# Session weights picked on chip by GpSimd, a two-layer stage in pairs of steps, and a new order of a convolution's products

## The chip, the cores and the metric

The kernel runs on one core of a Trainium2 chip. The metric is the device time of one execution in microseconds. Three runs of the kernel before took 442.81, 443.94 and 447.25 us; the median is 443.94.

## The reference, cut to what matters

The input x has 64 batches of 64 channels of 1024 time steps, in fp32. Two layers follow each other, each added to its input.

```
# layer 0: a long convolution along time, one kernel row K per channel
K = 2 * einsum('hn,hnl->hl', Ct, exp(dtA * arange(1024))).real
y = irfft(rfft(x, 2048) * rfft(K, 2048))[..., :1024] + x * D
x = x + y * (time < length1[batch])
# layer 1: a small network with weights chosen by the batch's session
W, b = W_sess[session[batch]], b_sess[session[batch]]      # 8 sessions, 64 x 128
h = gelu(einsum('bct,bch->bht', x * (channel < count[batch]), W) + b)
out = einsum('bht,hs->bst', h, W2) + b2
x = x + out * (time < length2[batch])
```

## The kernel before

**First stage: the convolution.** The channels are taken in 32 pairs, four pairs to a body, eight bodies (`PG`, `BODIES`). For a pair, the rows of 64 batches x 1024 steps of x lie in `xin`; TensorE transposes them into `ps_t` (L766). ScalarE copies them twice, to fp32 `xf` and to the rounded `xh` (L468, L469), and VectorE makes the remainder `xl` (L648). The kernel row of each channel, as a 128 x 1024 Toeplitz tile `wf`, is read from DRAM by SyncE (L264, `load_w`); ScalarE rounds it to `wh` (L485), VectorE makes `wl` (L684). TensorE then forms the products of the eight time chunks (`conv`, L790 to L825): for lags c below `SPLIT` = 5 three fast products (`wh` x `xh`, `wl` x `xh`, `wh` x `xl`, L813), for the lags 5 and 6 one fp32 product (L810), and for the diagonal's upper half one fp32 product with 64 columns (L822), which for channel 0 goes to one half of the partitions and for channel 1 to the other. VectorE evacuates each channel's result with its mask (`keep_y`, L689), GpSimd adds x (L420), and SyncE writes it to DRAM (`xcd`, L213, four DMAs per pair).

The kernel rows themselves are made in the same stage, four channels at a time (16 rounds): VectorE prepares angles (L241 to L245, L554, L556), ScalarE takes sines (L455, L458), VectorE makes factors (L632 to L638), TensorE multiplies (L773), VectorE adds the diagonal to `krow` (L643) and SyncE stores it to DRAM (`kr`, L268). A weight load of an even pair waits for that store (`k_stored`).

**What sets the order around the change.** Each engine's program is written out by hand and runs in order. SyncE's per pair k of a body: the weight load of pair k+2; the four output stores of pair k-1, each channel's after its `x_added`; for odd k the store of a round of kernel rows; then `load_weights` (L280), which for each of two batches reads a session number from `sids` into a register (L283) and loads 32 KB of `w_sess` to `wb` (L284). VectorE's per pair: angles (k even), `xl` of pair k+1, the first `wl`, factors (k even) or `krow` (k odd), the second `wl`, then the evacuation of pair k. GpSimd masks the weights of a body once, in the body after it (`mask_weights`, L407), ahead of its eight additions. TensorE in `conv`: the lag-0 products of both channels, the 64-column ones of both, then all the rest of channel 0 (and its `conv_done`), then all the rest of channel 1.

**The turn.** The last channel's result has the x added by VectorE (L731) and its two parts stored by SyncE and ScalarE; the remaining rows of pairs 0 and 1 are then read back (L209), and the second stage starts.

**Second stage: the two layers.** 32 pairs of batches, each in two halves of time: 64 steps. A step k is four matmuls `hidden` (L865, two batches on 64 rows each, with `wb`), two gelus on ScalarE (L526) into `hid`, which has two buffers, four matmuls `outputs` (L873, 64 columns each, with `w2_s`), a time mask (L739) and the evacuation `z` (L751) on VectorE, and the addition of `xc` on GpSimd (L432). TensorE goes `outputs(k)`, `hidden(k+2)`. `xc` holds four pairs of batches: SyncE loads pair q+4 (L352) and stores pair q (L356) once GpSimd has finished pair q. The matmul of each fp32 product shows in the trace as two records.

## Time and profile before

| what | value |
|---|---|
| median of three runs | 443.94 us (442.81 to 447.25) |
| the profiled execution | 445.15 us, span 443.2 us |
| TensorE busy | 409.1 us, 92% |
| VectorE, ScalarE, GpSimd busy | 323.4, 242.5, 185.7 us |
| ScalarE's rounding of weights waits for the weight load | 64.3 us |
| GpSimd's first-stage addition waits for VectorE (L420) | 154.1 us of idle, x63, mean 1323 ns |
| VectorE's evacuation (L689) | x64, mean 740 ns |
| DRAM read and written | 69.41 and 33.85 MB |
| chain that ended last, SyncE's queue and DMA | 30% and 21% of the span |

Times are microseconds, single instructions often nanoseconds. PE is TensorE's matmuls, PEld its weight loads, DVE is VectorE, ACT ScalarE, POOL GpSimd, and SPq and ACTq are the DMA issues of SyncE and ScalarE. L407 is line 407 of the kernel. Matmuls overlap in the pipe and their ends are modelled, so the distance between two starts says more than a duration. A group `x4` in a timeline is four instructions merged.

### The profile page before, as it was taken

To read this page: it belongs to the slowest core of one execution; us is meant where nothing else is said; L and a number is where in the kernel's file an instruction comes from. 1 tells how busy PE (TensorE), PEld (TensorE's weight loads), DVE (VectorE), ACT (ScalarE), POOL (GpSimd) and SP (SyncE) were. 2 spreads that over 40 slices of the span, in tenths; PEclk is the share of its full clock that TensorE was granted. 3 is DMA by queue.
4 is the path that set the end of the run, shared out by engine and by line. 5 is a ranking of instruction groups with operands and counts; after the bars stand their busy time and mean duration, and the time that the engine had idled before them with its cause. 6 is when DMAs were issued, how large, how long until landed. Compare 5 with 4: busy or idle time off the path is not lost.

```text
span 443.2 us, 7766 instructions
## 1 busy us (share of the span) xinstructions
PE 409.1 (92%) x2268; PEld 250.4 (57%) x2268; DVE 323.4 (73%) x541; ACT 242.5 (55%) x321; POOL 185.7 (42%) x160
## 2 busy tenths in 40 slices
PE   2199999999998999999999999988999999999995
PEld 1068788787776777867866887862222222222221
DVE  6859987787877967958959865451767777777775
ACT  4573853664654745636636544332665665665663
POOL 3203445225324334235224325240665665666654
PEclk9999999999999999999999999999999999999999
DMA  2389789999998899898988979965489889999883
GB/s 70 77 225 305 194 247 278 259 261 227 269 253 231 243 270 244 238 255 261 262 218 265 279 232 268 255 154 159 149 244 271 234 256 269 244 248 270 244 274 143
DMA packets 96380, 103.56 MB, mean 234 GB/s; under 512 B 10078, under 2 KB 79846, under 8 KB 96358
## 3 DMA queue, kind: packets, MB, share of 16 engines
q1 hardware_dynamic: 64214, 87.37, 69.5%
q10 hardware_dynamic: 32144, 15.92, 13.3%
q8 instruction: 11, 0.18, 0.2%
q14 instruction: 11, 0.09, 0.1%
HBM read 69.41 MB, written 33.85 MB: 233 GB/s over the span
## 4 chain that ended last, share of the span: by engine, by line
PE 31%; SPq 30%; DMA 21%; DVE 8%; issue 7%; ACT 2%; ACTq 0%; POOL 0%; DVEq 0%
SPq L213 19%; DMA kr<-krow 16%; PE ps_y L865 15%; PE ps_t L873 14%; SPq L284 4%; SPq L283 3%; DMA wf<-kr 3%; SPq L264 3%; DVE wl L684 1%; PE ps_y L813 1%; DVE yst L689 1%; DMA xc<-xcd 1%; DMA xcd<-yst 1%; ACT wh L485 1%; DMA ld<-in_L_cond_log_dt 1%
## 5 line engine op out<-in xcount | busy, mean ns | idle before, releaser
L420 POOL TENSOR_TENSOR yst<-yst,xin 128x512 f32<-128x512 f32 x63 | 82.3, 1323 | 154.1 <-DVE yst L689 154.1
L813 PE MATMUL ps_y<-wh,xh 128*128 128x384 f32 (+2 forms) x320 | 114.2, 357 | 4.7 <-DVE wl L684 4.0
L526 ACT ACTIVATE hid<-ps_y,cols 128x512 f32<-128x512 f32 x128 | 80.9, 685 | 65.0 <-PE ps_y L865 65.0
L432 POOL TENSOR_TENSOR z<-z,xc 128x512 f32<-128x512 f32 x63 | 80.0, 1270 | 61.3 <-DVE z L751 61.3
L684 DVE TENSOR_TENSOR wl<-wf,wh 128x896 fp32r<-128x896 f32 x64 | 70.4, 1103 | 46.5 <-ACT wh L485 46.4
L813 PE MATMUL ps_y<-wh,xl 128*128 128x384 f32 (+2 forms) x320 | 104.2, 326 | 0.0
L813 PE MATMUL ps_y<-wl,xh 128*128 128x384 f32 (+2 forms) x320 | 103.9, 325 | 0.0
L485 ACT CAST wh<-wf 128x896 fp32r<-128x896 f32 x64 | 58.5, 940 | 64.3 <-DMA wf<-kr 64.3
L813 PEld LDWEIGHTS ps_y<-wh,xh 128*128 128x128 f32 x320 | 60.1, 188 | 37.2 <-issue 28.9
L751 DVE SCALAR_TENSOR_TENSOR z<-ps_t,b_col,tmask 128x512 f32<-128x512 f32 x64 | 48.0, 750 | 42.8 <-PE ps_t L873 42.8
L865 PE MATMUL ps_y<-xc,wb 64*128 64x512 f32 x256 | 72.0, 640 | 1.5 <-DMA xc<-xcd 1.5
L873 PE MATMUL ps_t<-hid,w_s 128*64 128x512 f32 x256 | 69.0, 618 | 0.9 <-ACT hid L526 0.9
L468 ACT COPY xf<-ps_t 128x1024 f32<-128x1024 f32 x32 | 32.4, 1013 | 54.8 <-PE ps_t L766 42.2
L813 PEld LDWEIGHTS ps_y<-wh,xl 128*128 128x128 f32 x320 | 60.1, 188 | 2.8
L813 PEld LDWEIGHTS ps_y<-wl,xh 128*128 128x128 f32 x320 | 60.4, 189 | 1.2 <-issue 0.2
L689 DVE SCALAR_TENSOR_TENSOR yst<-duo_t,limit,ps_y 128x512 f32<-128x512 f16 x64 | 45.0, 740 | 6.4 <-PE ps_y L810 6.1
L739 DVE TENSOR_SCALAR tmask<-ps_k,cols 128x512 f16<-128x512 f32 x64 | 48.0, 751 | 2.2
L865 PEld LDWEIGHTS ps_y<-xc,wb 64*128 64x128 f32 x256 | 19.4, 184 | 53.0 <-ACT hid L526 50.3
L648 DVE TENSOR_TENSOR xl<-ps_t,xh 128x1024 fp32r<-128x1024 f32 x32 | 38.9, 1216 | 9.6 <-ACT xh L469 9.5
L766 PE MATMUL ps_t<-ident,xin 128*128 128x128 f32 x256 | 35.2, 283 | 8.2 <-DMA xin<-in_x 8.2
L873 PEld LDWEIGHTS ps_t<-hid,w_s 128*64 128x64 f32 x256 | 12.6, 134 | 49.6 <-ACT hid L526 48.8
L810 PE MATMUL ps_y<-wf,xf 128*128 128x128 f32 x256 | 38.8, 274 | 0.0
(123 smaller groups left out, 326.5 us busy)
## 6 DMA issues: line engine op xcount, KB each, us to landing
wf<-kr SPq DMA_DIRECT2D x31, 1024.0 KB, 7.1
xcd<-yst SPq DMA_DIRECT2D x127, 128.0 KB, 6.2
out<-z SPq DMA_DIRECT2D x31, 512.0 KB, 5.3
xc<-xcd SPq DMA_DIRECT2D x30, 512.0 KB, 4.4
xin<-in_x ACTq DMA_DIRECT2D x116, 128.0 KB, 6.4
wb<-in_L_cond_W_sess SPq DMA_DIRECT2D x64, 32.0 KB, 3.3
xin<-in_x SPq DMA_DIRECT2D x12, 128.0 KB, 3.2
wf<-kr SPq DMA_DIRECT2D x2, 512.0 KB, 4.9
```

The lines of the kernel that those rows point to most:

```text
L213: queue.dma_start(chunk_rows(xcd, q, h, g), yst[g * B:(g + 1) * B, k % 2, h]).then_inc(done, 16)
L420: nc.gpsimd.tensor_tensor(own, own, xin[:, k // 2, k % 2], ALU.add).then_inc(x_added, 1)
L432: nc.gpsimd.tensor_tensor(z[:, m % ZRING, half], z[:, m % ZRING, half], xc[:, m % PG, half], ALU.add).then_inc(out_done, 1)
L485: nc.scalar.copy(wh[:, k % 4, P:], wf[:, k % GROUP, P:]).then_inc(wh_done, 1)
L526: nc.scalar.activation(hid[:, k % 2, b, :], ps_h[:, k % 2, b, :], ACT.Gelu, bias=cols[:, k // 2, b:b + 1]).then_inc(hid_done, 1)
L684: nc.vector.tensor_tensor(wl[:, k % 4, P:], wf[:, k % GROUP, P:], wh[:, k % 4, P:], ALU.subtract).then_inc(wl_done, 1)
L689: nc.vector.scalar_tensor_tensor(yst[:, (k // 2) % 2, k % 2].rearrange("p m t -> p (m t)"), duo_t[:].rearrange("p m t -> p (m t)"), limit[ ...
L739: nc.vector.tensor_scalar(tmask[:, k % 2, :], ps_row[:, k % 2, :], cols[:, k // 2, 3:4], None, ALU.is_lt).then_inc(tmask_done, 1)
L751: nc.vector.scalar_tensor_tensor(z[:, m, half], ps_o[:, k % 2, :], b2_col[:], tmask[:, k % 2, :], ALU.add, ALU.mult).then_inc(z_done, 1)
L813: last = nc.tensor.matmul(dst, v[:, xs, h, cols], lags(w, (2 * k + h) % 4, c, duos), start=(c == 0 and t == 0), stop=False)
L865: last = nc.tensor.matmul(ps_h[:, k % 2, b, :], wb[own, q, :], xc[own, q % PG, half], start=True, stop=True)
L873: last = nc.tensor.matmul(ps_o[b * C:(b + 1) * C, k % 2, :], w2_s[:], hid[:, k % 2, b, :], start=True, stop=True)
```

## The change

The 64 weight loads of SyncE with their register loads are dropped. `w_sess` is loaded whole at the start, twice (once for each half of the partitions), into the new tile `ws`. GpSimd reads the session number into a register and multiplies the chosen 64 x 128 slice by the channel mask into `wb`, two such products per pair, after its addition of the pair's second channel; in the last body three pairs' worth in each of two gaps and two in the third. `hid` has four buffers and lies in the second half of `wf`. The second stage's TensorE order becomes `hidden` for both halves of pair q+1, then `outputs` for both halves of pair q. In `conv` the split products with lags 1 to 4 of both channels come right after the lag-0 ones, then the 64-column fp32 ones of both, then the lags 5 and 6 of channel 0 and of channel 1.

```diff
@@ -126,10 +126,11 @@
         yst = sb("yst", [P, 2, 2, DUOS, P])
 
         xc = sb("xc", [P, PG, T])
-        hid = sb("hid", [P, 2, 2, HALF])
+        hid = wf[:, 4:8].rearrange("p k (b t) -> p k b t", b=2)
         tmask = sb("tmask", [P, 2, HALF], F16)
         z = sb("z", [P, ZRING, T])
         wb = sb("wb", [P, PAIRS, HID])
+        ws = sb("ws", [P, SESS, HID])
 
         row_i = xc[:, PG - 1, :].bitcast(I32)
 
@@ -191,7 +192,7 @@
         y_last = sem("y_last")
         y_stored = [sem(f"y_stored{n}") for n in range(2)]
         xc_loaded = [sem(f"xc_loaded{n}") for n in range(PG)]
-        wb_loaded = sem("wb_loaded")
+        in_ws = sem("in_ws")
         wb_masked = sem("wb_masked")
         row_done = sem("row_done")
         mm1_done = sem("mm1_done")
@@ -276,13 +277,6 @@
             def store_y(i, k):
                 for h in range(2):
                     store_channel(i, k, h)
-
-            def load_weights(i, k):
-
-                for b in range(2):
-                    s = sp.value_load(sids[0:1, bass.ds(i * GROUP + (2 * k + b), 1)], min_val=0, max_val=SESS - 1)
-                    sp.dma_start(wb[b * C:(b + 1) * C, bass.ds(i * PG + k, 1), :].rearrange("c q n -> c (q n)"),
-                                 w_sess[bass.ds(s, 1)].rearrange("s c n -> (s c) n")).then_inc(wb_loaded, 16)
 
             def load_first_x(k):
                 for h in range(2):
@@ -312,6 +306,8 @@
             sp.dma_start(sids[:], sid.rearrange("(a b) -> a b", a=1)).then_inc(in_sids, 16)
             sp.dma_start(bs[:], b_sess).then_inc(in_late, 16)
             sp.dma_start(w2_s[:], w2).then_inc(in_late, 16)
+            for b in range(2):
+                sp.dma_start(ws[b * C:(b + 1) * C], w_sess.rearrange("s c n -> c s n")).then_inc(in_ws, 16)
             sp.dma_start(b2_col[:], bass.AP(b2.tensor, 0, [[0, 2], [1, C], [1, 1]])).then_inc(in_late, 16)
 
             def body1(i):
@@ -322,11 +318,6 @@
                         store_y(i - (k == 0), (k - 1) % PG)
                     if k % 2 == 1 and makes(i):
                         store_kernels(i * 2 + (k // 2 + AHEAD))
-                    if isinstance(i, int) and i == 0 and k == 0:
-                        sp.wait_ge(in_sids, 16)
-                    elif k == 0:
-                        sp.wait_ge(wb_loaded, i * (GROUP * 16))
-                    load_weights(i, k)
                     if isinstance(i, int) and i == BODIES - 1 and k == 1:
                         sp.wait_ge(tables_done, 1)
                         for n in range(2):
@@ -401,17 +392,21 @@
             pool.wait_ge(krow_done, 1)
             decay_arguments(nc.gpsimd, slice(GROUP, 2 * GROUP), mag_arg[1])
 
-            def mask_weights(i):
-                own = bass.ds(i * PG, PG)
-                pool.wait_ge(wb_loaded, i * (GROUP * 16) + GROUP * 16)
-                nc.gpsimd.tensor_tensor(wb[:, own, :], wb[:, own, :],
-                                        cols[:, own, 2:3].to_broadcast([P, PG, HID]), ALU.mult
-                                        ).then_inc(wb_masked, 1)
+            def pick_weights(i, k):
+                pair = bass.ds(i * PG + k, 1)
+                for b in range(2):
+                    own = slice(b * C, (b + 1) * C)
+                    own_sid = pool.value_load(sids[0:1, bass.ds(i * GROUP + (2 * k + b), 1)], min_val=0, max_val=SESS - 1)
+                    nc.gpsimd.tensor_tensor(wb[own, pair, :], ws[own, bass.ds(own_sid, 1), :],
+                                            cols[own, pair, 2:3].to_broadcast([C, 1, HID]), ALU.mult
+                                            ).then_inc(wb_masked, 1)
+                    pool.wait_ge(wb_masked, i * GROUP + (2 * k + b + 1))
 
             def body1(i):
                 if not (isinstance(i, int) and i == 0):
                     pool.wait_ge(tables_done, 1)
-                    mask_weights(i - 1)
+                    pool.wait_ge(in_sids, 16)
+                    pool.wait_ge(in_ws, 32)
                 for k in range(GROUP):
                     if isinstance(i, int) and i == BODIES - 1 and k == GROUP - 1:
                         break
@@ -421,9 +416,15 @@
                                             ).then_inc(x_added, 1)
                     if k == 0 and decays_left(i):
                         decay_arguments(nc.gpsimd, bass.ds(i * GROUP + 2 * GROUP, GROUP), mag_arg[1])
+                    if k % 2 == 1 and not (isinstance(i, int) and i == 0):
+                        pool.wait_ge(x_added, i * GROUP + (k + 1))
+                        if isinstance(i, int) and i == BODIES - 1:
+                            for n in range(3 * (k // 2), min(3 * (k // 2) + 3, 2 * PG)):
+                                pick_weights(i - 1 + n // PG, n % PG)
+                        else:
+                            pick_weights(i - 1, k // 2)
 
             bodies_of(pool, body1)
-            mask_weights(BODIES - 1)
 
 
             for k in range(STEPS - 1):
@@ -521,9 +522,9 @@
 
             for k in range(STEPS):
                 act.wait_ge(mm1_done, k + 1)
-                need(act, mm2_done, k - 1)
+                need(act, mm2_done, k - 3)
                 for b in range(2):
-                    nc.scalar.activation(hid[:, k % 2, b, :], ps_h[:, k % 2, b, :], ACT.Gelu,
+                    nc.scalar.activation(hid[:, k % 4, b, :], ps_h[:, k % 2, b, :], ACT.Gelu,
                                          bias=cols[:, k // 2, b:b + 1]).then_inc(hid_done, 1)
 
 
@@ -818,12 +819,15 @@
                     pe.wait_ge(wl_done, i * GROUP + (2 * k + h + 1))
                     duo_product(h, 0)
                 for h in range(2):
+                    for c in range(1, SPLIT):
+                        duo_product(h, c)
+                for h in range(2):
                     first = slice(0, B) if h == 0 else slice((CH - 1) * B, CH * B)
                     nc.tensor.matmul(
                         ps_y[(1 - h) * B:(2 - h) * B, 2 * (k % 2) + h, :].rearrange("p (m t) -> p m t", t=P),
                         xf[:, xs, h, first], lags(wf, 2 * k + h, -1, DUOS), start=False, stop=False)
                 for h in range(2):
-                    for c in range(1, CH - 1):
+                    for c in range(SPLIT, CH - 1):
                         last = duo_product(h, c)
                     last.then_inc(conv_done, 1)
 
@@ -848,13 +852,13 @@
 
 
             pe.wait_ge(y_done, C)
-            pe.wait_ge(wb_masked, BODIES - 1)
+            pe.wait_ge(wb_masked, (BODIES - 1) * GROUP)
 
             def hidden(k):
                 q, half = k // 2, slice((k % 2) * HALF, (k % 2 + 1) * HALF)
                 need(pe, hid_done, 2 * (k - 2) + 2)
                 if k % 2 == 0 and q == PAIRS - PG:
-                    pe.wait_ge(wb_masked, BODIES)
+                    pe.wait_ge(wb_masked, B)
                 if k == 0:
                     pe.wait_ge(early_rows, 32)
                     pe.wait_ge(late_rows, 32)
@@ -870,16 +874,18 @@
                 pe.wait_ge(hid_done, 2 * k + 2)
                 need(pe, z_done, k - 1)
                 for b in range(2):
-                    last = nc.tensor.matmul(ps_o[b * C:(b + 1) * C, k % 2, :], w2_s[:], hid[:, k % 2, b, :],
+                    last = nc.tensor.matmul(ps_o[b * C:(b + 1) * C, k % 2, :], w2_s[:], hid[:, k % 4, b, :],
                                             start=True, stop=True)
                 last.then_inc(mm2_done, 1)
 
             for k in range(2):
                 hidden(k)
-            for k in range(STEPS):
-                outputs(k)
-                if k + 2 < STEPS:
-                    hidden(k + 2)
+            for q in range(PAIRS):
+                if q + 1 < PAIRS:
+                    for k in range(2 * q + 2, 2 * q + 4):
+                        hidden(k)
+                for k in range(2 * q, 2 * q + 2):
+                    outputs(k)
 
 
 _INS = ["x", "itok_B_78_3631", "itok_B_0_7", "itok_B_2182_4065", "_lenS", "L0_cond_log_dt", "L0_cond_C",
```

## Rows read from the trace of the kernel before

**Rows 1.** Busy time by stage: stretch, length, engines, granted clock, DMA share, GB/s.

```profile
22.00:290.00 268.00, 258.90 (x1672) 207.20 (x1671) 205.35 (x324) 149.36 (x176) 93.36 (x73) 1.00 0.90 252
...
305.83:439.05 133.22, 132.36 (x512) 32.05 (x512) 93.84 (x125) 80.93 (x128) 79.29 (x63) 1.00 0.80 235
```

**Rows 2.** Timeline of PE, first stage: start, length, engine, line, operation [idle before].

```profile
43.41 1.09 PE L766 MATMUL ps_t<-ident,xin 128*128 128x128 f32 x8
...
107.99 1.04 PE L766 MATMUL ps_t<-ident,xin 128*128 128x128 f32 x8
...
280.30 1.04 PE L766 MATMUL ps_t<-ident,xin 128*128 128x128 f32 x8
...
289.97 0.47 PE L813 MATMUL ps_y<-wh,xh 128*128 128x512 f32 x1 [1.52 <-DVE wl L684]
```

**Rows 3.** Timeline of the SyncE queue in the first stage.

```profile
128.27 0.63 SPq L268 DMA_DIRECT2D kr<-krow  x1
...
133.68 0.40 SPq L264 DMA_DIRECT2D wf<-kr  x1
134.41 3.44 SPq L213 DMA_DIRECT2D xcd<-yst  x4
139.16 1.99 SPq L284 DMA_DIRECT2D wb<-in_L_cond_W_sess  x2
...
141.98 3.43 SPq L213 DMA_DIRECT2D xcd<-yst  x4
145.72 0.63 SPq L268 DMA_DIRECT2D kr<-krow  x1
```

**Rows 4.** Timeline of ACT and DVE in the same stretch.

```profile
141.06 0.94 ACT L485 CAST wh<-wf 128x896 fp32r<-128x896 f32 x1 [4.51 <-DMA wf<-kr]
...
143.04 0.18 DVE L643 TENSOR_TENSOR krow<-ps_k,dplace 128x32 f32<-128x32 f32 x1
```

**Rows 5.** Timeline of a step of the second stage.

```profile
361.03 1.13 PE L865 MATMUL ps_y<-xc,wb 64*128 64x512 f32 x4
...
361.93 0.75 DVE L739 TENSOR_SCALAR tmask<-ps_k,cols 128x512 f16<-128x512 f32 x1
...
362.09 1.08 PE L873 MATMUL ps_t<-hid,w_s 128*64 128x512 f32 x4
...
363.28 0.33 SPq L352 DMA_DIRECT2D xc<-xcd  x1
```

**Rows 6.** Timeline of PE at the start of the second stage.

```profile
305.83 1.99 PE L865 MATMUL ps_y<-xc,wb 64*128 64x512 f32 x8 [1.48 <-DMA xc<-xcd]
```

**Rows 7.** Timeline of POOL and DVE where a weight mask runs.

```profile
135.03 1.05 POOL L407 TENSOR_TENSOR wb<-wb,cols  x1 [4.72 <-DMA wb<-in_L_cond_W_sess]
135.09 1.93 DVE L684 TENSOR_TENSOR wl<-wf,wh 128x896 fp32r<-128x896 f32 x1
```

**Rows 8.** Timeline of SyncE and DVE near the start.

```profile
29.42 0.47 SPq L264 DMA_DIRECT2D wf<-kr  x1
...
42.11 1.08 DVE L684 TENSOR_TENSOR wl<-wf,wh 128x896 fp32r<-128x896 f32 x1
```

**Rows 9.** Timeline of PE between the two channels of a pair.

```profile
261.17 0.61 PE L810 MATMUL ps_y<-wf,xf 128*128 128x128 f32 x4
261.53 0.42 PE L813 MATMUL ps_y<-wh,xh 128*128 128x384 f32 x1
261.79 0.34 PE L813 MATMUL ps_y<-wl,xh 128*128 128x384 f32 x1
261.96 0.34 PE L813 MATMUL ps_y<-wh,xl 128*128 128x384 f32 x1
```

**Rows 10.** Timeline of the SyncE queue at the turn between the stages.

```profile
294.48 5.13 SPq L213 DMA_DIRECT2D xcd<-yst  x7
```

**Rows 11.** Chain of waits at the turn: start, length, what.

```profile
297.03 0.46 PE ps_y L810 x4
```

**Rows 12.** The line of the input loads, second stage: issue to landing.

```profile
DMA to landing us min/median/max: 4.2/4.4/5.8
```

## The prediction

> **What bounds the kernel now.** I read the busy time by stage first. The first stage (the long convolution) keeps TensorE busy for 258.90 of 268.00 us, the second (the two layers) for 132.36 of 133.22 us, both at a granted clock of 1.00 [rows 1]. Both look bound by TensorE, so two questions remain: who causes the idle microseconds of the first stage, and is TensorE's own time in the second stage all work?
>
> For the first I took the starts of the input transposes, one group per pair of channels [rows 2]. From 43.41 to 107.99 us eight pairs pass in 64.58 us, 16.14 us per two pairs, with TensorE never waiting. From 107.99 to 280.30 us twenty pairs need 172.31 us, 17.23 per two; and the last pair starts its products 1.52 us late. So TensorE could run at 16.14, and something slower sets 17.23.
>
> The SyncE queue shows what [rows 3]. A kernel row is stored at 128.27; the next even weight load waits for that store and is issued at 133.68 (5.41 us later). ScalarE had waited for this load until 141.06 (7.38 us), VectorE reaches the next kernel row at 143.04 and has it at 143.22 [rows 4]. The store of it could start there, but starts at 145.72: SyncE is issuing four output stores from 141.98 to 145.41, and these are late because the two session-weight loads with their register loads sat ahead, from the end of the former stores at 137.85 (134.41 + 3.44) to 141.15, 3.3 us. So the ring is 5.41 + 7.38 + 2.16 = 14.95 us of real dependence and 2.5 us of queue: 17.45, about the 17.23 of the whole stretch. Without the queue 14.95 is under TensorE's 16.14.
>
> For the second question I compared group lengths. In the steady second stage, the four hidden matmuls hold TensorE from 361.03 to 362.09 (1.06 us) and the outputs take the rest of the step [rows 5], which is 133.22/64 = 2.08 us [rows 1], so 1.01 to 1.02. But at the stage's start eight hidden matmuls stand in one row and are busy for 1.99 us, against 1.13 for four [rows 5, 6]: four more of the same kind cost 0.86. The difference, 0.20 us for a hidden group and 0.15 for an output group, is paid at the switch between 64-row and 64-column shapes.
>
> **The change, part by part.**
>
> Session weights off SyncE's queue. Gone are 64 register loads and 64 issues, 3.3 us per pair [rows 3]. What remains for two pairs is 5.41 (kernel store to even load), two times 3.4 of stores, and 0.4 plus small gaps for the odd load: about 13 us, under 16.14. In the ring only the 14.95 us stay, so TensorE takes over as the bound. What is late next is the weight load itself, with 1.2 us of slack in the ring. Gain: 172.31 - 10 x 16.14 = 10.9 us, plus the last pair's 1.52 us, together 12.4 us.
>
> Where its work goes. GpSimd now makes 64 small products (64 x 128) in place of eight of 128 x 512 at 1.05 us [rows 7]. No row shows that shape; between a quarter of 1.05 (0.26 us) and 1.05 I take 0.3, since its elements per partition are a quarter. With two register loads a pair adds 2 to 4 us to GpSimd after its second addition, where it waits for VectorE in any case (154.1 us of idle there on the page's list). Hidden. In the last body three pairs of channels, and not one, are picked in a gap, some 3 to 6 us in an 8 us gap: still hidden. If not, the output stores behind it on SyncE come later.
>
> The two table loads at the start. Each holds 512 pieces of 512 B, 256 KB. They stand ahead of one small load and of the pair-2 weight load issued at 29.42, whose use by VectorE is at 42.11 [rows 8]. Issue costs between 0.4 us (a large load) [rows 3] and 1.7 us (twice the 0.86 of a store with half the pieces) each; I take 1.3. With 7.4 us of landing and 0.94 of ScalarE there are 42.11 - 29.42 - 7.4 - 0.95 = 4.3 us of slack, against 2.6 of issue and 2 of transfer (0.5 MB at the 252 GB/s of [rows 1]). I charge 0.3 us; the bounds are 0 and 2.
>
> The new order of the first stage's products. It brings the fp32 products together. Is a switch between fp32 and the split kind paid for? Four fp32 products start at 261.17, the first split one at 261.53, the next at 261.79: 0.62 us for these five. Inside a run of one kind, a split product costs 0.17 (261.79 to 261.96) and a further fp32 one 0.11: eight transposes are busy for 1.04 us, four fp32 products for 0.61 [rows 2, 9]. That gives 4 x 0.11 + 0.17 = 0.61, so this switch is free. The 64-column group still stands between two full-size neighbours. Value 0; bounds -0.2 and +0.1 us per pair, 6 us less or 3 more over 32 pairs. The first channel's result is announced 0.5 us before the end of the pair rather than 2.3. VectorE's two evacuations then run 0.2 to 0.4 us later, and GpSimd's additions and the stores follow. VectorE still has over 1 us before TensorE needs it. I charge 0.6 us in all for such delays in the places without slack (bounds 0 and 4).
>
> The turn between the stages. Here the delay shows. TensorE ends at E = 297.49 with 0.46 us of the second channel's fp32 products [rows 10, 11]. In the new order the first channel is done only at E - 0.46; its evacuation (0.74, the page's mean of L689) ends at E + 0.3, GpSimd's addition (1.32, the page's mean of L420) at E + 1.65, and then SyncE issues its two parts and the very last one at 0.73 each (seven in 5.13), to E + 3.8. Now the seventh is issued by 299.61, E + 2.1 [rows 10, 11]. The row loads wait for it: +1.7 us (bounds 0.5 and 2.5).
>
> The second stage in pairs of steps. Of four switches per pair two go: 0.20 + 0.15 = 0.35 us. Over 32 pairs 11.2 us, from 4.14 to 3.79 us per pair. ScalarE's two gelus for a step take 1.27, 2.54 per pair; the four hidden buffers let it run ahead. VectorE has four operations of 0.75, 3.0 of 3.79 us. What is late next is the input ring of four pairs. A load is issued at 363.28, 2.25 us after the last output matmul that it depends on (361.03) [rows 5]; in pairs of steps VectorE has a mask of 0.75 between the two results, so 2.83 us; it lands in 4.4 (median; 5.8 at most) [rows 12]. That is 7.25 us against two pairs, 7.58: 0.3 of slack. When a landing is late, TensorE waits with 3.79 us of its work still ahead of it, so three pairs then take 3.79 + 2.83 + 0.05 + landing. With more bytes per microsecond some landings will exceed it. I charge 0.7 us; at the 5.8 us of the longest, always, a pair would take (6.67 + 5.8)/3 = 4.16 and all the gain would be gone.
>
> **Sum.** -12.4 + 0.3 + 0.6 + 1.7 - 11.2 + 0.7 = -20.3 us. The profiled execution took 445.15 us with a span of 443.2, so 424.85 by it; it lay 1.2 above the median of the runs, 443.94, which gives 423.6. I predict 423.9, nearer the second.
>
> A rule that speaks against the change. When a mask of weights ran on GpSimd at 135.03, the VectorE subtraction started at 135.09 took 1.93 us in place of 1.08 [rows 7], a loss of 0.85. The Trainium skill (SBUF — State Buffer, on the shared port pair) says that a GpSimd operation and a VectorE one with two SBUF inputs exclude each other for a whole instruction. The row agrees, and by the rule every one of 64 picks may hold VectorE up. The size here comes from the rows: two picks of 0.3 per pair are 0.6 us on an engine with over 1 us of slack. It costs nothing in the sum, and is the mechanism of the slower rival.
>
> **Rivals.**
>
> A, the forecast: both gains. 50%, 419.5 to 428.
>
> B, the first stage stays bound elsewhere: loads slow down as the stores crowd them, the ring of 14.95 grows past 16.14, or the later evacuation pushes VectorE. For it: 9.3 us landings exist and the DMA engines are busy at 0.90 already [rows 1]. Against it: 8 pairs ran at 16.14. At 16.8 for two pairs 4.3 us of the 12.4 are left: 432. At 16.5, 427 to 428. 17%.
>
> C, the input ring binds the second stage: landings of 5.3 us give 3.99 per pair and leave a gain of 5; 429, and up to 434. 14%.
>
> D, the fp32 and split switches do cost something that I don't see, and the order gains 3 to 6 us: 419. 11%.
>
> E, slower: picks on GpSimd hold VectorE and delay GpSimd's own additions. Decides from the point where a register load and a pick take over 2.7 us together, so that two pass the 5.5 us gap (8.07 us less two additions); or where each pick costs VectorE 0.85 twice per pair, and the additions' delay comes on top, over 2 us per pair against about 1 of slack. To undo 20.3 us and add 1% over 28 pairs it needs another 0.9 us in each, 25 us in all: 448 to 452. Nothing but the row at 135.03 speaks for it. 4%.
>
> F, the change moves nothing in the first stage (the store queue was not the cause) and little in the second: 438 to 442. 4%.
>
> **Range and chances.** From D's middle, 418.5, to the worse ends of B and C, 432.5: some 2 in 10 of the chance lies outside (the ends of D, B and C, then E and F). Under 1% (4.4 us) a measurement here can't tell from none. Faster by over that, under 439.5: A to D and half of F, 93%. Within: 4%. Slower: 3%.
>
> **What would show it.** In the changed kernel's profile: transposes about 16.1 us apart for two pairs all through, SyncE's kernel store right behind the kernel row, "ScalarE waits for the weight load" well under its 64.3 us; the same 1.01 us of the 64-column group and no shorter pair; the last output part about 3 us behind TensorE's end; 3.8 us per pair in the second stage and the input loads landing under 4.7. I am wrong if two pairs still take over 16.6, if hidden matmuls wait for input, or if VectorE's subtractions often last 1.4 us and more.

## The result, and the profile after

The changed kernel takes 433.9 us (median of 4 runs, 433.25 to 435.35); the kernel before took 444.99 beside it. The ratio is 0.976 (95% interval 0.973 to 0.979): faster by 2.4%, 11 us. The forecast was 423.9, with a range that ended at 432.5. The direction was right; the gain is about half of the one forecast. The profiled execution has a span of 431.6 us against 443.2.

The granted clock was 1.00 before; here it is 0.986 on average. Stages of the changed kernel (busy time by stage; the columns are those of [rows 1], with TensorE's weight loads second): the turn, the first four steps of hidden matmuls, the rest.

```profile
287.24:302.46 15.22, 6.87 (x17) 2.73 (x16) 3.01 (x5) 0.00 (x0) 3.94 (x6) 0.82 0.52 113
302.46:308.65 6.19, 6.18 (x16) 2.04 (x16) 0.00 (x0) 3.54 (x6) 0.00 (x0) 0.63 0.27 104
308.65:426.80 118.15, 117.65 (x498) 36.10 (x496) 90.74 (x125) 74.12 (x123) 78.69 (x62) 1.00 0.87 258
```

The turn takes 15.4 us (the window opens 0.16 us into it) and the steps behind it run at a clock of 0.63; before, 8.5 us passed from the last product to the first hidden matmul, at 1.00. The rest of the second stage is at full clock.

To see where the 11.6 us of span came from I read five moments in each trace (the first four are starts of matmuls on TensorE, us):

| | before | changed | difference of the stretch |
|---|---|---|---|
| seventh group of transposes | 67.47 | 69.40 | +1.9 |
| last product over, idle matmuls begin | 297.31 | 287.08 | -12.2 |
| first hidden matmul | 305.83 | 302.46 | +6.9 |
| last output matmul | 438.47 | 426.16 | -8.9 |
| end of the span | 443.15 | 431.55 | +0.7 |

The first stage does what was forecast. The transposes of TensorE, as in [rows 2]:

```profile
93.85 1.04 PE L767 MATMUL ps_t<-ident,xin 128*128 128x128 f32 x8
...
101.74 1.04 PE L767 MATMUL ps_t<-ident,xin 128*128 128x128 f32 x8
...
110.02 1.04 PE L767 MATMUL ps_t<-ident,xin 128*128 128x128 f32 x8
```

16.17 us for two pairs; it stays there up to the last pairs, where before it was 17.2. SyncE's queue, as in [rows 3], and VectorE's kernel row, as in [rows 4]:

```profile
137.22 3.65 SPq L214 DMA_DIRECT2D xcd<-yst  x4
141.17 0.58 SPq L269 DMA_DIRECT2D kr<-krow  x1
144.22 0.39 SPq L265 DMA_DIRECT2D wf<-kr  x1
144.85 3.27 SPq L214 DMA_DIRECT2D xcd<-yst  x4
148.33 0.52 SPq L265 DMA_DIRECT2D wf<-kr  x1
```

```profile
140.18 0.18 DVE L644 TENSOR_TENSOR krow<-ps_k,dplace 128x32 f32<-128x32 f32 x1
```

The kernel row is ready at 140.36 and stored at 141.17, 0.8 us later in place of 2.5, and the weight load follows in 3.1 us and not 5.4. In the page, ScalarE waits 8.9 us for weight loads where it waited 64.3.

The second stage too, once it runs (timeline, as in [rows 5]; a step has two hidden and two output matmuls of two records each, so x4 is a step and x8 a pair of batches):

```profile
340.80 1.99 PE L869 MATMUL ps_y<-xc,wb 64*128 64x512 f32 x8
...
342.72 1.94 PE L877 MATMUL ps_t<-wf,w_s 128*64 128x512 f32 x8
...
343.64 0.33 SPq L343 DMA_DIRECT2D xc<-xcd  x1
...
344.59 1.99 PE L869 MATMUL ps_y<-xc,wb 64*128 64x512 f32 x8
```

A pair of batches takes 3.79 us (340.80 to 344.59), as forecast. The loads land in 4.3 us (median; 4.6 at most once the stage runs, 5.3 for one issued at the turn). The next input load is issued 2.83 us behind the outputs that it depends on (the group before ended at 340.80), also as worked out.

The turn is where it goes wrong. POOL, VectorE's evacuation of the last pair but one, and SyncE's queue, around TensorE's end at 287.08:

```profile
275.11 3.46 POOL L415 TENSOR_TENSOR yst<-yst,xin 128x512 f32<-128x512 f32 x2
279.31 0.47 POOL L400 TENSOR_TENSOR wb<-ws,cols 64x128 f32<-64x128 f32 x1 [0.74 <-POOL yst L415]
279.82 1.41 DVE L690 SCALAR_TENSOR_TENSOR yst<-duo_t,limit,ps_y 128x512 f32<-128x512 f16 x2 [0.30 <-PE ps_y L811]
...
284.23 0.39 POOL L400 TENSOR_TENSOR wb<-ws,cols 64x128 f32<-64x128 f32 x1 [0.73 <-POOL wb L400]
285.36 0.40 POOL L400 TENSOR_TENSOR wb<-ws,cols 64x128 f32<-64x128 f32 x1 [0.74 <-POOL wb L400]
285.84 2.49 POOL L415 TENSOR_TENSOR yst<-yst,xin 128x512 f32<-128x512 f32 x2
...
287.13 9.58 SPq L214 DMA_DIRECT2D xcd<-yst  x7
...
289.36 0.39 POOL L400 TENSOR_TENSOR wb<-ws,cols 64x128 f32<-64x128 f32 x1 [1.03 <-issue]
...
293.02 0.40 POOL L400 TENSOR_TENSOR wb<-ws,cols 64x128 f32<-64x128 f32 x1 [0.74 <-POOL wb L400]
293.50 1.26 POOL L415 TENSOR_TENSOR yst<-yst,xin 128x512 f32<-128x512 f32 x1
...
298.69 0.32 SPq L210 DMA_DIRECT2D xc<-xcd  x1
...
302.46 1.22 PE L869 MATMUL ps_y<-xc,wb 64*128 64x512 f32 x2 [8.35 <-DMA xc<-xcd]
```

A pick (one of the two products for a pair) is a 0.40 us product (median) with 0.73 us of register load and waits ahead of it: 1.13. Six of them (6.8 us) hold GpSimd until 285.76, so the additions of the last pair but one, whose first input VectorE had by about 280.6, start only at 285.84; four more picks follow; and the addition of the last pair's first channel, whose input VectorE had by about 287.6, starts at 293.50. The delay builds up over the gaps: the additions of the pair before (at 275.11; VectorE had the first input at 271.85) were 3.3 us behind VectorE, these are 5.3 behind, and the last pair's first channel 6.0. The last stores, the read-back of the rows and the first hidden matmul (idle 8.35 us before it) all stand behind it: SyncE has issued its last store 9.6 us after TensorE's end (287.13 + 9.58), where before it was 2.3 [rows 10].

### The profile page after: what moved, and what is told of

Its sections match the earlier page's. It is cut to its first block, busy times and chain, and to the rows that moved or that the text cites. A ratio compares the mean times of both kernels' runs of the same rounds, so it can differ in the third digit from the quotient of the medians.

```text
span 431.6 us, 7782 instructions
## 1 busy us (share of the span) xinstructions
PE 397.9 (92%) x2268; PEld 261.9 (61%) x2268; DVE 328.1 (76%) x541; ACT 237.6 (55%) x321; POOL 216.5 (50%) x217
## 4 chain that ended last, share of the span: by engine, by line
PE 75%; DMA 7%; DVE 6%; POOL 4%; issue 2%; POOLq 2%; SPq 2%; ACT 1%; ACTq 0%; DVEq 0%
PE ps_y L814 29%; PE ps_y L869 15%; PE ps_t L877 13%; PE ps_y L811 6%; PE ps_y L826 6%; PE ps_t L767 5%; DMA wf<-kr 3%; POOL yst L415 2%; DMA xin<-in_x 2%; POOLq L399 2%; POOL wb L400 2%; DMA xc<-xcd 1%; PE ps_k L774 1%; SPq L284 1%; DMA xcd<-yst 1%
## 5 line engine op out<-in xcount | busy, mean ns | idle before, releaser
L415 POOL TENSOR_TENSOR yst<-yst,xin 128x512 f32<-128x512 f32 x63 | 83.8, 1347 | 82.9 <-DVE yst L690 82.2
L527 ACT ACTIVATE wf<-ps_y,cols 128x512 f32<-128x512 f32 x128 | 77.7, 688 | 66.9 <-PE ps_y L869 66.9
L814 PE MATMUL ps_y<-wh,xh 128*128 128x384 f32 (+2 forms) x320 | 107.8, 337 | 0.0
L685 DVE TENSOR_TENSOR wl<-wf,wh 128x896 fp32r<-128x896 f32 x64 | 75.5, 1183 | 3.9 <-ACT wh L486 3.7
L869 PE MATMUL ps_y<-xc,wb 64*128 64x512 f32 x256 | 65.9, 635 | 8.4 <-DMA xc<-xcd 8.3
L400 POOL TENSOR_TENSOR wb<-ws,cols (+1 forms) x64 | 38.7, 605 | 64.5 <-issue 32.1
L877 PE MATMUL ps_t<-wf,w_s 128*64 128x512 f32 x256 | 62.2, 605 | 0.5 <-DVE z L752 0.4
L869 PEld LDWEIGHTS ps_y<-xc,wb 64*128 64x128 f32 x256 | 22.7, 192 | 51.0 <-ACT wf L527 26.8
L811 PEld LDWEIGHTS ps_y<-wf,xf 128*128 128x128 f32 x256 | 31.0, 191 | 26.0 <-issue 26.0
```

The source lines that it names most:

```text
L415: nc.gpsimd.tensor_tensor(own, own, xin[:, k // 2, k % 2], ALU.add).then_inc(x_added, 1)
L527: nc.scalar.activation(hid[:, k % 4, b, :], ps_h[:, k % 2, b, :], ACT.Gelu, bias=cols[:, k // 2, b:b + 1]).then_inc(hid_done, 1)
L685: nc.vector.tensor_tensor(wl[:, k % 4, P:], wf[:, k % GROUP, P:], wh[:, k % 4, P:], ALU.subtract).then_inc(wl_done, 1)
L811: return nc.tensor.matmul(dst, xf[:, xs, h, cols], lags(wf, 2 * k + h, c, duos), start=False, stop=(c == CH - 2))
L814: last = nc.tensor.matmul(dst, v[:, xs, h, cols], lags(w, (2 * k + h) % 4, c, duos), start=(c == 0 and t == 0), stop=False)
L869: last = nc.tensor.matmul(ps_h[:, k % 2, b, :], wb[own, q, :], xc[own, q % PG, half], start=True, stop=True)
```

## The experiments

All ratios are to the kernel before, run beside it on the same chip. The changed kernel's is 0.976.

**The picks moved** out of the way of the additions:

```diff
-                        if isinstance(i, int) and i == BODIES - 1:
-                            for n in range(3 * (k // 2), min(3 * (k // 2) + 3, 2 * PG)):
-                                pick_weights(i - 1 + n // PG, n % PG)
-                        else:
-                            pick_weights(i - 1, k // 2)
+                        pick_weights(i - 1, k // 2)
             bodies_of(pool, body1)
+            for n in range(PG - 1, 2 * PG):
+                pick_weights(BODIES - 2 + n // PG, n % PG)
```

> The changed kernel, but in the last body GpSimd picks one pair's weights per gap and makes the remaining five pairs' after its last addition. In the changed kernel the turn from TensorE's last convolution product to the first hidden matmul lasts 15.2 us, against 8.3 before. Theory T1 (the picks stand ahead of GpSimd's additions): the addition of the last pair's first channel starts about 1 us behind TensorE's end instead of 6.3 us, the turn falls to 10 to 10.5 us, and TensorE's clock no longer drops to 0.5 in it, worth another 1.5 to 2 us: 426 to 428 us. Rival T2 (the turn is long because the new order of products finishes both channels at once, or the row loads are slow): under 1 us of gain, 433 to 434 us.

Measured: 427.67 us, ratio 0.960 (0.954 to 0.965). T1 holds for the wait, T2 falls. GpSimd and TensorE at the turn (timeline):

```profile
287.42 7.03 PE L849 MATMUL ps_t<-xf,ident 128*128 128x512 f32 x16
...
288.07 1.26 POOL L415 TENSOR_TENSOR yst<-yst,xin 128x512 f32<-128x512 f32 x1 [1.73 <-DVE yst L688]
...
289.29 0.84 POOL L400 TENSOR_TENSOR wb<-ws,cols 64x128 f32<-64x128 f32 x1
...
297.74 4.55 PE L867 MATMUL ps_y<-xc,wb 64*128 64x512 f32 x12 [3.29 <-DMA xc<-xcd]
```

The addition now waits for VectorE, at 288.07, and the turn is 10.3 us instead of 15.4. T1's part on the clock did not come true: it still drops, if only for 3.4 us (after 3.29 us of idling), and the first outputs come 5.9 us behind the first hidden matmul (6.2 in the changed kernel).

**The clock by itself**: `for _ in range(8)` of the idle matmuls becomes `range(16)` in the changed kernel.

> The changed kernel, with 16 instead of 8 idle matmuls of TensorE in the turn, so that it works up to about 1 us before the row loads land. It tells the price of the clock from that of the wait. If the half clock at the start of the second stage costs 1.5 to 2 us of its own (first outputs 6.2 us behind the first hidden matmul in place of some 4.5): 432 us, the turn still 15.2 us. If the clock's drop falls into a wait on ScalarE anyway: 433.9, no change.

Measured: 432.61 us, ratio 0.970 (0.965 to 0.976). TensorE:

```profile
285.82 13.90 PE L851 MATMUL ps_t<-xf,ident 128*128 128x512 f32 x32
301.59 1.99 PE L869 MATMUL ps_y<-xc,wb 64*128 64x512 f32 x8 [1.87 <-DMA xc<-xcd]
304.07 2.29 PE L869 MATMUL ps_y<-xc,wb 64*128 64x512 f32 x8 [0.50 <-ACT wf L527]
306.29 1.94 PE L877 MATMUL ps_t<-wf,w_s 128*64 128x512 f32 x8
```

The clock holds, and the first outputs come 4.70 us behind the first hidden matmul, not 6.20: the half clock costs 1.5 us. (The 4.70 returns in e9, e11 and e12, where the clock holds too.) The medians, 433.9 and 432.6, were taken on different occasions and the intervals of the two ratios overlap, so this price rests on the traces. In this trace seven pairs in a row later waited for their input, among them:

```profile
350.25 1.99 PE L869 MATMUL ps_y<-xc,wb 64*128 64x512 f32 x8 [0.39 <-DMA xc<-xcd]
...
370.80 1.99 PE L869 MATMUL ps_y<-xc,wb 64*128 64x512 f32 x8 [0.44 <-DMA xc<-xcd]
```

These pairs took 4.05 to 4.3 us and cost 2.6 us in all. One landing took 5.9 us there. So the slack of 0.3 us in the ring of four inputs is as thin as forecast; in the other traces of this second stage none (the changed kernel's own) to five pairs are late, for 1.0 us at most.

**The second stage alone**, in the kernel before:

```diff
-        hid = sb("hid", [P, 2, 2, HALF])
+        hid = wf[:, 4:8].rearrange("p k (b t) -> p k b t", b=2)
...
-            for k in range(STEPS):
-                outputs(k)
-                if k + 2 < STEPS:
-                    hidden(k + 2)
+            for q in range(PAIRS):
+                if q + 1 < PAIRS:
+                    for k in range(2 * q + 2, 2 * q + 4):
+                        hidden(k)
+                for k in range(2 * q, 2 * q + 2):
+                    outputs(k)
```

> The kernel before, with the second stage alone changed: four hidden buffers in the second half of the weight tile and pairs of steps. If only the switches between shapes are paid for: 4.14 to 3.79 us per pair, 31 pairs, less 0 to 0.7 us at the start: ratio 0.975 to 0.977 to the kernel before, about 434 us where that takes 444.5, and the hidden matmuls wait for no input. If the ring of four input pairs held it up: over 436.

Measured: 436.09 us, ratio 0.978 (0.971 to 0.985). The interval holds the theory's 0.975 to 0.977, but the median also lies a hair over the 436 of the rival, so the time doesn't part the two. The trace does: the pairs take 3.79 us but for four at 3.9 to 4.2, which waited for their input and cost 1.0 us, a small part of the rival's loss.

What the 3.79 shows is that alternating between hidden and output matmuls twice a pair rather than four times saves 0.35 us. That the change of shape is what is paid for, and not the change of tiles that goes with it, was not tested apart.

The turn took 10.0 us here and not 8.5, and the clock dropped for 3.4 us, though nothing at the turn was changed. SyncE's session loads are still there in e3, and they end 1.1 us before TensorE does (2.9 in the kernel before); the seven stores behind them end 3.9 us after TensorE's end, not 2.3. So with those loads in the queue the length of the turn depends on how far behind TensorE SyncE happens to be.

**The weights alone**, in the kernel before (the old order, step by step, picks placed as in the change). The hidden tile, with its two buffers, had to go into the weight tile here as well: `ws` takes 4096 B of each partition, and beside a hidden tile of its own 3648 are left, so the exact counterpart does not fit.

> The kernel before, with the session weights picked by GpSimd as in the changed kernel, and the hidden tile (still two buffers) in the weight tile for want of room; old order of products, second stage step by step. The first stage gains 10 us (two pairs in 16.14 us in place of 17.2, less 1.9 at the start), the turn loses 6.6 us by the picks ahead of the last addition, the half clock some 1 to 1.5. Theory T1: ratio 0.992 to 0.996, about 441 to 442 us. Rival (the picks are hidden, the turn is long for another reason): 434 to 435 us.

Measured: 442.52 us, ratio 0.993 (0.991 to 0.996), as T1 said of the ratio. The trace has both halves: two pairs in 16.13 us, and

```profile
285.62 7.03 PE L848 MATMUL ps_t<-xf,ident 128*128 128x512 f32 x16
300.50 3.79 PE L866 MATMUL ps_y<-xc,wb 64*128 64x512 f32 x8 [7.84 <-DMA xc<-xcd]
```

a turn of 14.9 us. By itself, the part that frees SyncE's queue is worth 0.7%: the last body gives back most of what the other seven gain (6.4 us at the turn and 1.2 from the first hidden matmul to the first outputs).

**The order alone**, in the kernel before, and **the old order** in the changed kernel:

```diff
+                for h in range(2):
+                    for c in range(1, SPLIT):
+                        duo_product(h, c)
                 for h in range(2):
                     first = slice(0, B) if h == 0 else slice((CH - 1) * B, CH * B)
...
-                    for c in range(1, CH - 1):
+                    for c in range(SPLIT, CH - 1):
```

> The kernel before, with only the new order of products in the first stage. SyncE still sets the pace there, so the rate shows nothing; each pair's first channel is announced 0.5 in place of 2.3 us ahead of its end. Theory: the turn grows by 1.0 to 1.8 us and nothing else changes: ratio 1.002 to 1.004, 445.5 to 446.5 us. Rival: the later additions delay SyncE's stores, which are on its critical ring, by up to 0.5 us per two pairs: ratio 1.01 or more. Rival (grouped fp32 products are cheaper): under 0.995.

> The changed kernel with the old order of products in the first stage. Theory: the order is worth nothing to TensorE (two pairs take 16.14 to 16.17 us either way), and it brings GpSimd the last pair's first channel 2.2 us before TensorE's end rather than 0.5. But while the picks hold GpSimd until 293.4 it can't use that: 433.5 to 434.5, no change. Rival (the order makes the turn long): 431.5 to 432.5. Rival (the order helped TensorE by 0.1 to 0.2 us per pair): 437 to 440.

Measured: 445.04 us, ratio 1.002 (0.9985 to 1.005), that is not to be told from no change, for the order alone. Its profile's turn is 10.1 us, against 8.5, but with the session loads in SyncE's queue that alone proves nothing (e3 had 10.0 in the old order). With the old order in the changed kernel 432.43, ratio 0.971 (0.965 to 0.977), which overlaps the changed kernel's interval (0.973 to 0.979). The time is the one I had expected if the order makes the turn long, but the trace says otherwise: the turn is 15.1 us, so the long turn isn't the order's. What is shorter is the first stage, by 1.4 us (below). A better place to see the order is behind the moved picks:

> The changed kernel with the picks moved as in e1 (427.7 us), and the old order of the first stage's products. Now that GpSimd is free at the turn, theory: the last pair's first channel is added and stored 1.7 us earlier, the turn is 8.5 us in place of 10.3, and the clock holds: 424.5 to 426 us. Rival (the turn hangs on the row loads and the second channel alone): 427 to 428 us.

Measured: 424.26 us, ratio 0.952 (0.950 to 0.954), against 0.960 (0.957 to 0.962) for the new order beside it (the kernel of the next paragraph). TensorE at the turn:

```profile
285.99 7.03 PE L846 MATMUL ps_t<-xf,ident 128*128 128x512 f32 x16
294.70 1.99 PE L864 MATMUL ps_y<-xc,wb 64*128 64x512 f32 x8 [1.67 <-DMA xc<-xcd]
```

8.7 us, and the clock holds. The new order costs 1.6 us at the turn, and by the forecast's mechanism: SyncE has issued its last store 2.3 us after TensorE's end in the old order (before, e9, e11, e12) and 4.1 in the new (e1, e8, e10). Through the clock it costs 1.2 more (5.93 us to the first outputs in e1, 4.70 here). In the body two pairs take 16.13 us in the old order and 16.17 in the new: 0.7 us over the stage. At its end there is more: in most traces of the new order the last pair's x comes late, by 0.6 us in the changed kernel, and in none of those of the old order behind a freed queue. From the seventh transposes to the last product it is 216.2 us in all five of the old order (e4, e5b, e9, e11, e12) and 216.9 to 217.7 in e7, e10, e2, e1 and the changed kernel. The new order gains nothing anywhere.

**The masks apart**: with the picks moved, VectorE evacuates both steps of a pair before it makes the next two time masks.

> As e1 (427.7 us), with VectorE's two evacuations of a pair back to back in the second stage and the two time masks behind them, so that the load of the next input is issued 0.1 to 0.6 us earlier. Theory (the ring of four input pairs has only 0.3 us of slack, and hidden matmuls wait 0.2 to 0.4 us for it in some pairs): those waits vanish and all pairs take 3.79 us: 425.5 to 427.5 us. Rival (the waits are rare enough to cost nothing, or the mask's place never mattered since GpSimd is the slower one): 427.5 to 428.2, the median within 0.5 us of e1.

Measured: 427.78 us, ratio 0.960: the rival's time. The load is issued 2.6 us behind the outputs in place of 2.83, since GpSimd's two additions (2.49 us together) now stand back to back behind VectorE's first. The trace bears out the theory's mechanism all the same: no pair waits for its input, here and in e9 and e12, which have the same order on VectorE. But the waits were worth 0.2 us in e1, and the end behind the last outputs takes 5.9 us in these three in place of 5.4.

**The picks doubled**: a second product of the same size behind each pick, on top of the moved picks.

> As e1 (picks moved; 427.7 us), with a second product of the same size, of 64 partitions by 128 elements and thrown away, behind every pick: 1.5 us instead of 1.13 per pick, 3.1 per pair. It asks how near GpSimd is to the edge in the body of the first stage, and what its holding up of VectorE costs there. Theory (gap of 5.5 us, VectorE with over 1 us of slack): two pairs stay at 16.17 us and the time within 1.5 us of e1, 427 to 429. Rival (each GpSimd product blocks a VectorE subtraction that TensorE waits for): 0.3 us or more per pair, over 436.

Measured: 430.6 us, ratio 0.968 (0.962 to 0.974); I expected 427 to 429, and over 436 by the rival. Two pairs take 16.31 us in the mean, but not evenly: most take 16.17 to 16.23, and the loss is in one stretch (16.4 to 17.4, between 93 and 135 us) and at the last pair. GpSimd, x loads and TensorE:

```profile
114.06 2.53 POOL L420 TENSOR_TENSOR yst<-yst,xin 128x512 f32<-128x512 f32 x2 [0.16 <-POOL spare L406]
...
127.12 1.09 PE L770 MATMUL ps_t<-ident,xin 128*128 128x128 f32 x8 [0.41 <-DMA xin<-in_x]
...
274.35 1.07 PE L770 MATMUL ps_t<-ident,xin 128*128 128x128 f32 x8 [1.86 <-DMA xin<-in_x]
```

In three of four pairs GpSimd's additions now start right behind its products (0.16 us): its gap is used up. An x load waits for the additions that free its buffer, and two of TensorE's three waits in this stage after 80 us are for x, 1.86 us at the last pair where e1 has 0.44. VectorE's `wl` subtractions average 1259 ns, where they are 1169 in e1 (48 of each between 80 and 270 us), but the median is 1.08 us in both; 8 of them, and not 4, take over 1.4 us. So a product holds up a subtraction now and then, and far less than the 0.3 us and more per pair of the rival. With one product per pick the slack covers both.

**The table loads later**, first by two pairs in the changed kernel:

> The changed kernel with the two loads of the session table behind the stores of pair 1 in the first body, instead of ahead of the pair-2 weight load. Theory: these loads are what makes ScalarE wait 4.29 us for the pair-2 weight load at the start, and the first stage's first six pairs 1.9 us longer than before; the pair-6 transposes come at 67.5 to 68 us in place of 69.4: 431.5 to 432.5 us. Rival (the start is longer because SyncE now issues the next weight load too early and the two share the DMA engines): under 0.5 us of gain.

Measured: 433.79 us, ratio 0.977 (0.969 to 0.985). A miss. In the changed kernel the early wait for the pair-2 weights is there:

```profile
42.41 0.94 ACT L486 CAST wh<-wf 128x896 fp32r<-128x896 f32 x1 [4.29 <-DMA wf<-kr]
```

and in this one it is gone; but the x of the sixth pair came late instead:

```profile
60.90 1.09 PE L768 MATMUL ps_t<-ident,xin 128*128 128x128 f32 x8 [1.27 <-DMA xin<-in_x]
```

so the seventh transposes still come at 68.84 (69.40; before 67.47). That is no gain that one trace could show: with the table loads in their first place the seventh transposes come anywhere from 68.5 (e2) to 69.9 us (e1, e9).

**All together**: picks moved, old order, masks apart, nine idle matmuls. And once more with the table loads at the end of the first body.

> Picks moved, old order of products, masks apart, and nine idle matmuls in place of eight in the turn so that TensorE stays at its full clock until the second stage. From e1's 427.7: 1.7 us off by the turn, 1.5 by the clock, 0 to 1 by the input ring: 423 to 425 us, ratio 0.952 to 0.957. Rival (only the picks matter): 427 to 428.

> As e9 (424.2 us, ratio 0.952), with the two loads of the session table at the end of the first body, behind the fourth pair's stores and kernel rows, where the DMA engines have caught up. In e7 the loads stood behind the third pair's, the early wait of ScalarE (4.3 us) was gone, yet TensorE then waited 1.3 us for x and came to the seventh group of transposes only 0.6 us sooner. Theory (the 0.5 MB delay whichever transfer stands behind them, until the inputs run ahead): the seventh transposes come at 67.3 to 68 us, 1.5 to 2 us sooner, and the time is 422.3 to 423.5. Rival (the early start is slow because SyncE issues two weight loads at once, with or without the table): no change, 424 to 424.5.

Measured: 424.2 us, ratio 0.952 (0.950 to 0.954), no better than e11: the masks and the ninth matmul add nothing once the turn is short (the clock holds in e11 already). With the table later 422.21, ratio 0.951 (0.948 to 0.955). Its trace shows the start repaired:

```profile
59.65 1.09 PE L768 MATMUL ps_t<-ident,xin 128*128 128x128 f32 x8 [0.17 <-DMA xin<-in_x]
...
67.58 1.04 PE L768 MATMUL ps_t<-ident,xin 128*128 128x128 f32 x8
```

and ends 2.0 us before e9's (420.2 against 422.2 us of span). The 67.58 is outside the 68.5 to 69.9 above, and near the kernel before's 67.47. The runs of the kernel before were also 1.8 us faster beside this one, so the ratios don't part the two; what the later load is worth in time stays open, at 0 to 2 us. This version beats both kernels.

## Why the prediction was wrong, point by point

The step that failed is the one on where GpSimd's work goes: "In the last body three pairs of channels, and not one, are picked in a gap, some 3 to 6 us in an 8 us gap: still hidden." Three pairs are six picks at 1.13 us, 6.8 us; and the gap is not 8 us but the 5.5 us that the text itself used for the slower rival, a pair's period less two additions. The price of one pair was right: 2 to 4 us by the sentence ahead of it, 2.3 measured. Three times that is 6 to 12 us and not the 3 to 6 of the text, and already the lower end fills the gap. The prediction saw the outcome ("the output stores behind it on SyncE come later") and gave it no price. It cost 5.1 us at the turn (e1: 15.4 to 10.3). The medians of 433.9 and 427.7 are 6.2 apart, the two profiled executions 4.8 (the fastest of the one kernel, the slowest of the other). The clock has little part in that, since it drops in e1 too: from the first hidden matmul to the first outputs the traces differ by 0.3 us. Nor was there a term for the clock: 1.5 us from the first hidden matmul to the first outputs (e2).

The terms of the sum beside their measured values:

| term | forecast | measured | from |
|---|---|---|---|
| SyncE's queue freed | -12.4 | -12.2 | seventh transposes to last product |
| table loads at the start | +0.3 | +1.9 | first six pairs; 1.1 to 2.5 in the other traces |
| delays in the first stage | +0.6 | +1.4 | after against e4: 0.6 by 16.17 against 16.13, 0.8 at the last pairs |
| turn, the order's part | +1.7 | +1.6 | e1 against e11 |
| turn, the picks' part | 0 | +5.3 | after, against 8.5 + 1.6 |
| second stage | -11.2 | -11.0 | e9, first hidden to last output |
| half clock | none | +1.5 | e2 |
| input ring | +0.7 | 0 | after; 2.6 in e2 |

The third row's 1.4 us lie inside the first row's -12.2. 0.6 of them are the order's own cost on TensorE, for which the prediction had a value of 0 (bounds -0.2 and +0.1 us per pair; 0.02 measured), and not a delay. From the first outputs to the span's end the changed kernel's trace has another 1.3 us that no term held (0.6 more than e9 up to the last output, 0.7 after it); with them the measured column, without its third row, gives the -11.6 us of the spans. They are paid at the very end of the kernel, for no pair of this trace is late. So the second stage's -11.0, which ends at the last output, flatters the forecast: counted to the end of the span e9 gains 9.8. Part of the end is VectorE's last addition, which takes 1.20 us where it took 0.69, for now a GpSimd addition runs beside it. In the changed kernel:

```profile
427.05 1.26 POOL L433 TENSOR_TENSOR z<-z,xc 128x512 f32<-128x512 f32 x1 [0.18 <-DVE z L752]
427.67 1.20 DVE L756 TENSOR_TENSOR z<-z,xc 128x512 f32<-128x512 f32 x1
```

In the kernel before:

```profile
438.51 1.26 POOL L432 TENSOR_TENSOR z<-z,xc 128x512 f32<-128x512 f32 x1 [0.79 <-DVE z L751]
439.90 0.69 DVE L755 TENSOR_TENSOR z<-z,xc 128x512 f32<-128x512 f32 x1
```

- What bounded the kernel was read rightly. The ring of kernel row, store, weight load and subtraction was held open by SyncE's queue, and TensorE took over at its own 16.14. Rival B fell: weight loads landed a little later (median 7.9 us, before 7.1), but the kernel store's wait shrank by more, and the ring stayed under 16.14. Its two prices don't agree with each other: 16.8 us for two pairs gives 432 only if the last pair's 1.52 us are lost too, and 16.5 then gives 429; 427 to 428 keeps them.
- The switch between 64-row and 64-column shapes was priced from one row [rows 6] and the pair's 3.79 us hit to a hundredth.
- Rival C was real as a mechanism and small in size: slack of 0.3 us, a few late landings. Its full price never came: 2.6 us in the worst trace (e2).
- Rival D, a gain by the new order, fell: 16.13 against 16.17.
- Rival E, picks that hold up the additions and VectorE, was the right mechanism at the wrong place. I priced it as a loss in each of 28 pairs and gave it 4%; in the body it costs nothing that TensorE waits for, and its whole price is paid once, in the last body, where there are three times as many. The part of it that counts is GpSimd's own additions; VectorE's subtractions went from 1.10 us in the mean before to 1.16.

## What to carry to other kernels

Work moved to an idle engine is hidden only where that engine is idle: take the gap from its own rows, at the place of the last and most crowded iteration, and count all that a unit costs (here 0.73 us of register load and wait for a 0.40 us product). Work that no one needs yet belongs behind the last item that someone waits for. And at a turn between stages each microsecond is full price, and a longer turn may cost the clock as well.

## What was not expected of the hardware

**TensorE's clock after a short idle.** It dropped to 0.5, the lower of its two levels (1.2 of 2.4 GHz), where TensorE had stood idle between the idle matmuls and the first hidden one: by the idle time before that matmul, it held at 0.7 (e9), 1.0 (e12), 1.5 (before), 1.7 (e11) and 1.9 us (e2), and fell at 3.0 (e3), 3.1 (e6), 3.2 (e10), 3.3 (e1), 3.6 (e8), 7.8 (e5b), 8.1 (e4), 8.35 (after) and 9.2 us (e7); it was low for 3.4 us in e1, e3 and e6, 6.8 in e8 and e10 and 10.2 in the last four. The Trainium skill (TensorE: Matmul & The Clock Gate, Part 1) describes two rates and that idling brings back the lower one, which these traces agree with.

**A register load on GpSimd** takes 0.30 us (median of 64; up to 0.96), close to SyncE's 0.30; but with the address arithmetic and waits the distance between two products is 1.13 us.

**A store in a freer queue landed sooner**: from the kernel row's store to the weight load that waits for it 4.9 to 6.5 us before (5.4 in the rows) and 2.9 to 3.9 after, once the stage runs, at the same 0.90 of DMA time. The output stores landed in 4.5 us (median, before 6.2), but the weight loads in 7.9 (before 7.1). I had taken 5.4 as fixed. What in the queue makes the difference was not tested.

**Two engines with additions side by side.** A VectorE addition of two SBUF tiles that takes 0.69 us by itself took 1.20 us at the end of the kernel beside a GpSimd addition, as shown above, and 1.27 in the turn of e1 (288.61), where a GpSimd addition had started at 288.07.
